# Eps of the layer norms carried by a third group of the statistics, in an eight-core attention block

## The edit

The statistics get nine columns instead of six, and one set for each value of eps. The last three columns are a third group that is written once at the start: count 0, mean 0, count times variance D * eps. The aggregate reads all nine, so that the variance it writes includes eps. The addition ahead of the power goes, with its tile and its signals, and GpSimd waits for the aggregate instead. The place of everything else in each engine's program is as it was.

```diff
-        stats, mv, vare, rstd = sb("stats", [P, T, 6]), sb("mv", [P, T, 2]), sb("vare", [P, T]), sb("rstd", [P, T])
+        stats, mv, rstd = sb("stats", [P, 2, T, 9]), sb("mv", [P, T, 2]), sb("rstd", [P, T])
...
-            def moments(t, stats_done):
-                nc.vector.bn_stats(stats[:, t, :], y[:, t, :]).then_inc(*stats_done.next(t))
-
-            def mean_var(t, mv_done):
-                nc.vector.bn_aggr(mv[:, t, :], stats[:, t, :]).then_inc(*mv_done.next(t))
-
-            def add_eps(t, eps, var_done):
-                nc.vector.tensor_scalar(vare[:, t:t + 1], mv[:, t, 1:2], eps, None, ALU.add).then_inc(*var_done.next(t))
+            def moments(t, later, stats_done):
+                nc.vector.bn_stats(stats[:, later, t, 0:6], y[:, t, :]).then_inc(*stats_done.next(t))
+
+            def mean_var(t, later, mv_done):
+                nc.vector.bn_aggr(mv[:, t, :], stats[:, later, t, :]).then_inc(*mv_done.next(t))
...
+            nc.vector.memset(stats[:, :, :, 6:8], 0.0)
+            nc.vector.memset(stats[:, 0, :, 8:9], D * l0.eps)
+            nc.vector.memset(stats[:, 1, :, 8:9], D * ca.eps).then_inc(eps_ready, 1)
             dve.wait_ge(ident_ready, 1)
...
             dve.wait_ge(mask_ready, 1)
+            dve.wait_ge(eps_ready, 1)
...
-            mean_var(0, ca.mv_done)
+            mean_var(0, 1, ca.mv_done)
             dve.wait_ge(*ca.acc_turned.at(1, 1))
             denominators(ca, 1, 1)
-            dve.wait_ge(*ca.mv_done.at(0))
-            add_eps(0, ca.eps, ca.var_done)
             dve.wait_ge(*ca.den_done.at(1, 1))
             normalise(ca, 1, 1)
...
-            mean_var(1, ff_mv)
+            mean_var(1, 1, ff_mv)
             dve.wait_ge(*ff_mv.at(1))
-            add_eps(1, 1e-5, ff_var)
             last_scaled(1)
...
-                nc.gpsimd.tensor_tensor(rstd[:, t:t + 1], vare[:, t:t + 1], neg_half[:, t:t + 1], ALU.pow
+                nc.gpsimd.tensor_tensor(rstd[:, t:t + 1], mv[:, t, 1:2], neg_half[:, t:t + 1], ALU.pow
                                         ).then_inc(*rstd_done.next(t))
...
-            pool.wait_ge(*ff_var.at(1))
+            pool.wait_ge(*ff_mv.at(1))
             root(1, ff_rstd)
```

More of the change, by code:

```diff
@@ L63 @@
         **dict.fromkeys(("q_full", "k_full", "v_full", "neg_turned", "out_full", "xnT_full", "k_out", "v_out",
-                 "negT_out", "xT_out_1", "q_out", "neg_high", "neg_low", "y_done", "stats_done", "mv_done", "var_done",
-                 "xn_done", "xT_out_0", "rstd_done", "xg_done", "xo_done"),
+                 "negT_out", "xT_out_1", "q_out", "neg_high", "neg_low", "y_done", "stats_done", "mv_done", "xn_done",
+                 "xT_out_0", "rstd_done", "xg_done", "xo_done"),
                         [(0,), (1,)]),
@@ L79 @@
         **dict.fromkeys(("q_full", "k_full", "v_full", "out_full", "xnT_full", "k_out", "v_out", "xT_out_1", "q_out",
-                 "y_done", "stats_done", "mv_done", "var_done", "xn_done", "xT_out_0", "rstd_done", "xg_done", "xo_done"),
+                 "y_done", "stats_done", "mv_done", "xn_done", "xT_out_0", "rstd_done", "xg_done", "xo_done"),
                         [(0,), (1,)]),
@@ L91 @@
         **dict.fromkeys(("q_full", "out_full", "xnT_full", "k_out", "xT_out_1", "q_out", "y_done", "stats_done",
-                 "mv_done", "var_done", "xn_done", "xT_out_0", "rstd_done", "xg_done", "xo_done"),
+                 "mv_done", "xn_done", "xT_out_0", "rstd_done", "xg_done", "xo_done"),
                         [(0,), (1,)]),
@@ L104 @@
                  (1, 4), (1, 5), (1, 6), (1, 7)],
-        **dict.fromkeys(("down_full", "ff_y", "ff_stats", "ff_mv", "ff_var", "ff_scaled", "ff_out", "ff_rstd"),
+        **dict.fromkeys(("down_full", "ff_y", "ff_stats", "ff_mv", "ff_scaled", "ff_out", "ff_rstd"),
                         [(0,), (1,)]),
@@ L147, in __init__ @@
         self.out_full, self.y_done, self.stats_done = signal("out_full"), signal("y_done"), signal("stats_done")
-        self.mv_done, self.var_done, self.rstd_done = signal("mv_done"), signal("var_done"), signal("rstd_done")
+        self.mv_done, self.rstd_done = signal("mv_done"), signal("rstd_done")
         self.xn_done, self.xnT_full = signal("xn_done"), signal("xnT_full")
@@ L225, in build @@
         zeros_ready, ident_filled, ident_ready = sem("zeros_ready"), sem("ident_filled"), sem("ident_ready")
-        mask_ready, max_ready, ones_ready, half_ready = (sem(n + "_ready") for n in ("mask", "max", "ones", "half"))
+        mask_ready, max_ready, ones_ready, half_ready, eps_ready = (sem(n + "_ready") for n in ("mask", "max", "ones", "half", "eps"))
         keep_ready, resid0_ready, beta_b2_ready = sem("keep_ready"), sem("resid0_ready"), sem("beta_b2_ready")
         up_full, gelu_done, down_full = (Signal(sem(n), ORDERS["ff"][n]) for n in ("up_full", "gelu_done", "down_full"))
-        ff_y, ff_stats, ff_mv, ff_var = (Signal(sem(n), ORDERS["ff"][n]) for n in ("ff_y", "ff_stats", "ff_mv", "ff_var"))
+        ff_y, ff_stats, ff_mv = (Signal(sem(n), ORDERS["ff"][n]) for n in ("ff_y", "ff_stats", "ff_mv"))
         ff_rstd, ff_scaled, ff_out = (Signal(sem(n), ORDERS["ff"][n]) for n in ("ff_rstd", "ff_scaled", "ff_out"))
@@ L868, in _ @@
             dve.wait_ge(*l0.y_done.at(0))
-            moments(0, l0.stats_done)
+            moments(0, 0, l0.stats_done)
             dve.wait_ge(*l0.stats_done.at(0))
-            mean_var(0, l0.mv_done)
-            dve.wait_ge(*l0.mv_done.at(0))
-            add_eps(0, l0.eps, l0.var_done)
+            mean_var(0, 0, l0.mv_done)
             dve.wait_ge(*l0.av_full.at(1, 0, 0))
@@ L896, in _ @@
             dve.wait_ge(*l0.y_done.at(1))
-            moments(1, l0.stats_done)
+            moments(1, 0, l0.stats_done)
             dve.wait_ge(*l0.stats_done.at(1))
-            mean_var(1, l0.mv_done)
-            dve.wait_ge(*l0.mv_done.at(1))
-            add_eps(1, l0.eps, l0.var_done)
+            mean_var(1, 0, l0.mv_done)
             dve.wait_ge(*sa.q_full.at(0))
@@ L942, in _ @@
             dve.wait_ge(*sa.y_done.at(0))
-            moments(0, sa.stats_done)
+            moments(0, 1, sa.stats_done)
             dve.wait_ge(*sa.stats_done.at(0))
-            mean_var(0, sa.mv_done)
-            dve.wait_ge(*sa.mv_done.at(0))
-            add_eps(0, sa.eps, sa.var_done)
+            mean_var(0, 1, sa.mv_done)
             dve.wait_ge(*sa.av_full.at(1, 1, 0))
@@ L974, in _ @@
             dve.wait_ge(*sa.y_done.at(1))
-            moments(1, sa.stats_done)
+            moments(1, 1, sa.stats_done)
             dve.wait_ge(*sa.stats_done.at(1))
-            mean_var(1, sa.mv_done)
-            dve.wait_ge(*sa.mv_done.at(1))
-            add_eps(1, sa.eps, sa.var_done)
+            mean_var(1, 1, sa.mv_done)
             dve.wait_ge(*sa.rstd_done.at(1))
@@ L1018, in _ @@
             dve.wait_ge(*ca.y_done.at(0))
-            moments(0, ca.stats_done)
+            moments(0, 1, ca.stats_done)
             dve.wait_ge(*ca.exp_done.at(1, 1, 0))
@@ L1049, in _ @@
             dve.wait_ge(*ca.y_done.at(1))
-            moments(1, ca.stats_done)
+            moments(1, 1, ca.stats_done)
             dve.wait_ge(*ca.stats_done.at(1))
-            mean_var(1, ca.mv_done)
-            dve.wait_ge(*ca.mv_done.at(1))
-            add_eps(1, ca.eps, ca.var_done)
+            mean_var(1, 1, ca.mv_done)
             dve.wait_ge(*ca.rstd_done.at(1))
@@ L1061, in _ @@
             dve.wait_ge(*ff_y.at(0))
-            moments(0, ff_stats)
+            moments(0, 1, ff_stats)
             dve.wait_ge(*ff_stats.at(0))
-            mean_var(0, ff_mv)
+            mean_var(0, 1, ff_mv)
             dve.wait_ge(*ff_mv.at(0))
-            add_eps(0, 1e-5, ff_var)
             last_scaled(0)
@@ L1074, in _ @@
             dve.wait_ge(*ff_y.at(1))
-            moments(1, ff_stats)
+            moments(1, 1, ff_stats)
             dve.wait_ge(*ff_stats.at(1))
-            mean_var(1, ff_mv)
+            mean_var(1, 1, ff_mv)
             dve.wait_ge(*ff_mv.at(1))
-            add_eps(1, 1e-5, ff_var)
             last_scaled(1)
@@ L1133, in _ @@
             last_beta()
-            pool.wait_ge(*l0.var_done.at(0))
+            pool.wait_ge(*l0.mv_done.at(0))
             root(0, l0.rstd_done)
@@ L1139, in _ @@
             shift_rows(l0, 0)
-            pool.wait_ge(*l0.var_done.at(1))
+            pool.wait_ge(*l0.mv_done.at(1))
             root(1, l0.rstd_done)
@@ L1145, in _ @@
             shift_rows(l0, 1)
-            pool.wait_ge(*sa.var_done.at(0))
+            pool.wait_ge(*sa.mv_done.at(0))
             root(0, sa.rstd_done)
@@ L1151, in _ @@
             shift_rows(sa, 0)
-            pool.wait_ge(*sa.var_done.at(1))
+            pool.wait_ge(*sa.mv_done.at(1))
             root(1, sa.rstd_done)
@@ L1155, in _ @@
             scale_rows(sa, 1)
-            pool.wait_ge(*ca.var_done.at(0))
+            pool.wait_ge(*ca.mv_done.at(0))
             root(0, ca.rstd_done)
@@ L1162, in _ @@
             shift_rows(ca, 0)
```

(4 more changed lines are left out.)

## What the kernel has to compute

```python
mu = jnp.mean(out, axis=-1, keepdims=True)
var = jnp.var(out, axis=-1, keepdims=True)
x = gamma * (out - mu) * jax.lax.rsqrt(var + 1e-6) + beta        # 16 heads of 16 before it, D = 256
...
a = mha(x, x, x, sa_wq, sa_wk, sa_wv, sa_wo, mask)
x = layer_norm(x + a, g1, be1)                                   # (x - mu) / sqrt(var + 1e-5) * g + b
a = mha(x, condition_seq, condition_seq, ca_wq, ca_wk, ca_wv, ca_wo, None)
x = layer_norm(x + a, g2, be2)
ff = jax.nn.gelu(x @ w1 + b1, approximate=False) @ w2 + b2
x = layer_norm(x + ff, g3, be3)
```

## The kernel as it stood

| | value |
|---|---|
| median of 3 runs | 90.95 us (90.8 to 100.56) |
| the profiled execution, its own time | 90.89 us |
| its span, slowest core (core 6) | 89.1 us |
| spans of the cores | 88.0 to 89.1 us |
| mean granted TensorE clock, dies 0 and 1 | 0.993, 0.998 of full speed |
| busy: TensorE matmul, VectorE, ScalarE, GpSimd | 77.3, 53.5, 39.7, 21.3 us |
| aggregate, 8 of them | 139 to 182 ns each |
| addition of eps, 8 of them | 107 to 154 ns each |
| power on GpSimd, 8 of them | 547 to 718 ns each |

### Its profile

One profiled execution on the slowest core, in us unless ns is written; L12 is line 12 of the kernel. 1 busy time (PEld: TensorE's weight loads), 2 busy tenths in 40 slices (PEclk: granted clock), 3 DMA queues, 4 the chain that ended last, 5 costly groups with the idle time before them and its releaser, 6 DMA issues.

```text
span 89.1 us, 2118 instructions; the slowest of 8 cores (88.0 to 89.1 us)
## 1 busy us (share of the span) xinstructions
PE 77.3 (87%) x901; PEld 57.2 (64%) x901; DVE 53.5 (60%) x132; ACT 39.7 (45%) x64; POOL 21.3 (24%) x37
## 2 busy tenths in 40 slices
PE   4999978995999999999999979699976999999700
PEld 1365636664775889695867767376463898999500
DVE  1003679996036987408699998789999721073170
ACT  6002021308996312496957211974792375243100
POOL 6900000193000261700000540700005620036030
PEclk9999999999999999999999999999999999999999
DMA  0989999999997000000000000000000000001001
GB/s 8 320 142 194 135 257 297 343 377 319 386 313 276 7 0 4 7 0 0 0 7 0 0 0 7 0 4 0 7 0 0 0 0 0 7 0 54 5 0 59
DMA packets 2457, 7.88 MB, mean 88 GB/s; under 512 B 272, under 2 KB 528, under 8 KB 2064
## 3 DMA queue, kind: packets, MB, share of 16 engines
q1 hardware_dynamic: 2448, 7.75, 30.0%
HBM read 7.48 MB, written 0.26 MB: 87 GB/s over the span
## 4 chain that ended last, share of the span: by engine, by line
PE 53%; DVE 19%; DMA 7%; ACT 7%; issue 6%; POOL 2%; SPq 1%; POOLq 1%; DVEq 0%
PE ps L246 52%; DMA qk<-in_qk 7%; DVE rneg L740 7%; ACT probs L576 6%; DVE probs L758 4%; DVE acc L761 2%; PE ps L249 2%; DVE context L769 1%; SPq L237 1%; POOL resid_ff L1110 1%; DVE stats L786 1%; POOLq L160 1%; POOL rstd L1102 1%; POOL xg L1106 1%; DVE ca_q L735 1%
## 5 line engine op out<-in xcount | busy, mean ns | idle before, releaser
L576 ACT ACTIVATE probs<-ps 128x1024 f32<-128x1024 f32 x24 | 23.6, 1023 | 11.9 <-PE ps L246 11.8
L1102 POOL TENSOR_TENSOR rstd<-vare,neg_half 128x1 f32<-128x1 f32 x8 | 4.8, 601 | 46.9 <-DVE vare L792 46.9
L758 DVE TENSOR_SCALAR probs<-probs 128x1024 f32<-128x1024 f32 x16 | 10.8, 689 | 3.9 <-ACT probs L576 3.9
L740 DVE TENSOR_REDUCE rneg<-ps 128x4 f32<-128x1024 f32 x8 | 9.4, 1219 | 0.9 <-PE ps L246 0.8
L246 PEld LDWEIGHTS ps<-ca_normT,w 128*128 128x128 f32 x64 | 8.3, 191 | 0.8 <-issue 0.3
L605 ACT ACTIVATE hidden<-ps,wo_pack 128x128 f32<-128x128 f32 x16 | 5.5, 366 | 7.1 <-PE ps L246 7.0
L246 PE MATMUL ps<-ca_normT,w 128*128 128x128 f32 x64 | 8.7, 276 | 0.0
L246 PE MATMUL ps<-w,hidden 128*128 128x256 f32 x32 | 8.4, 380 | 0.0
L761 DVE STREAM_TRANSPOSE acc<-ps 128x256 f32<-128x256 f32 x12 | 5.3, 442 | 4.9 <-PE ps L246 4.8
L1106 POOL TENSOR_TENSOR xg<-xn,rows 128x256 f32<-128x256 f32 x6 | 5.1, 853 | 2.9 <-DVE xn L795 2.9
L246 PEld LDWEIGHTS ps<-w,hidden 128*128 128x128 f32 x32 | 5.4, 191 | 0.4
(11 more groups left out here) (93 smaller groups left out, 134.8 us busy)
## 6 DMA issues: line engine op xcount, KB each, us to landing
w<-in_L_xattn_w SPq DMA_DIRECT2D x2, 1024.0 KB, 16.5
rows<-in_rows SPq DMA_DIRECT2D x1, 1152.0 KB, 14.0
sa_in<-in_sa_in SPq DMA_DIRECT2D x1, 768.0 KB, 12.9
ca_kv<-in_ca_kv SPq DMA_DIRECT2D x1, 512.0 KB, 12.4
xq_pack<-in_xq SPq DMA_DIRECT2D x1, 386.0 KB, 3.5
ck<-in_ck SPq DMA_DIRECT2D x1, 384.0 KB, 5.8
wo_pack<-in_wo_l SPq DMA_DIRECT2D x1, 266.5 KB, 10.3
qk<-in_qk SPq DMA_DIRECT2D x1, 256.0 KB, 6.6
```

The lines of the kernel that those rows point to most:

```text
L576: nc.scalar.activation(probs[2 * t + kt][:, 2 * p:2 * p + 2, :], ps[:, at:at + 2, :], ACT.Exp, scale=SCALE).then_inc(*ph.exp_done.next(t, ...
L740: nc.vector.tensor_reduce(rneg[:, t, half, 2 * p:2 * p + 2, :], ps[:, at:at + 2, :].rearrange("p j (e n) -> p j e n", e=EO), AX.X, ALU.max ...
L758: nc.vector.tensor_scalar(at, at, CLIP_LO, CLIP_HI, ALU.max, ALU.min).then_inc(*ph.clip_done.next(t, kt, p))
L1102: nc.gpsimd.tensor_tensor(rstd[:, t:t + 1], vare[:, t:t + 1], neg_half[:, t:t + 1], ALU.pow).then_inc(*rstd_done.next(t))
```

## Expected

The prediction took TensorE, or the joint ring of TensorE, ScalarE and VectorE, to bound most of the span, with only the last norm wholly exposed. Sum: 90.95 - 0.18 - 0.07 = 90.7 us, between 90.3 and 91.2.

## Measured

Change in run time: -0.59%.

The kernel after takes 90.5 us (median of 20 runs, 89.89 to 101.09) against 90.94 us of the kernel before (20 runs, 90.54 to 101.61). The ratio is 0.9941 with a 95% interval of 0.9915 to 0.9966, so about 0.54 us is gained (0.0059 x 90.94), between 0.3 and 0.8. The runs near 100 us, of both kernels, had one die slowed, and the ratio leaves them out.

What follows compares the result with a forecast made beforehand.

Steps and rivals of the forecast that it cites:

- The addition's slot at the end: End of the last norm: without the addition the power starts at 85.49, 0.18 us earlier, and final pass and store follow.
- The power's own duration: End of the last norm: the power on GpSimd was taken at 0.72 us, with only its start moved earlier.
- The pass that applies mean and gamma starts 0.07 us earlier and does not take the wait over: End of the last norm: the last pass's other operand comes 0.07 us earlier, so the last pass does not wait for it.
- The middle, 0.07 us: Ahead of the end: two VectorE waits for the power, 1.3 us; 0.1 us comes out if one holds TensorE; 0.07 entered.
- The addition in the first of the two feed-forward norms (79.23) counted as nothing: Feed-forward part: the addition's 0.16 us in the chain runs beside TensorE's matmuls with an issue gap behind; no gain.
- The memsets fall in idle time: Start of the kernel: three small added memsets on VectorE ahead of the first input cost nothing.
- The strongest way to the other side: Aggregate grows from 0.18 to 0.27 us, halving the end's gain; earlier powers stretch VectorE passes 0.1 us in several norms: 91.2 us.

## Looking back

### Why the prediction was right in direction and half as large as the gain

The kernel gained 0.54 us (ratio 0.9941). The main cause is the end of the last norm. From the start of the residual sum y, with which that norm begins, to the start of the last pass over the rows, the trace has 2.20 us before and 1.85 after, 0.35 less. About half of this is the addition of eps and its step. The other half is the power on GpSimd, which takes 0.55 us for 0.72: VectorE's pass that applies mean and gamma used to hold it back, and without the addition it no longer does. A further 0.21 us went in the middle, between the first transposes on TensorE and the first feed-forward norm, 0.18 of it by the self attention's two norms. Together the two stretches of the traces give 0.56 us. The prediction summed 0.18 and 0.07 us to 0.25 and gave 90.7 us; the time is 90.5 us. The number lay near because the whole effect is small: more than half of the gain was not in the sum.

- **The addition's slot at the end, 0.18 us.** Right as far as it went. The power starts 1.19 us after y for 1.38 before, 0.19 sooner.
- **The power's own duration: the step that failed.** The prediction took its 0.72 us as given and moved it. But 0.72 us was 0.55 us and a wait of 0.17: VectorE's pass that applies mean and gamma had started 0.17 us ahead, and the power ended only 0.42 us after that pass did (85.97 and 86.39). Without the addition both start nearly together (85.41 and 85.45), and the power takes 0.55 us. The trace of the kernel before held the sign: the same instruction on one column took 0.55 us in five norms, 0.63 in one and 0.72 in the two of the feed-forward part. With the change made in the two feed-forward norms alone, the power took 0.55 us and the end 1.85. With the kernel after and an addition, read by nobody, ahead of the power again, the power took 0.72 us and the end 2.20. With the kernel before and four useless additions that pushed the pass 0.08 us behind the power's start, the power took 0.55 us and the last norm ended 0.17 us sooner. With the kernel before and one of the pass's two tensors moved to PSUM, the power took 0.55 us though the pass still started 0.16 us ahead. The Trainium skill, SBUF — State Buffer, section "SBUF: two separate sides", says that VectorE and GpSimd share a port pair, and that a VectorE instruction with two SBUF inputs and a GpSimd instruction that reads SBUF exclude one another, the first to start holding the pair. The runs agree where VectorE leads by 0.16 us or more. Why the power is not held in the kernel after stays open: by the records the pass still starts 0.04 us ahead of it there, and with two useless additions in the kernel before a lead of 0.03 to 0.05 us held it, to 0.84 us.
- **The pass that applies mean and gamma starts 0.07 us earlier and does not take the wait over.** Right: it starts 1.15 us after y for 1.21. Its start against the power's was the clue not followed: 85.50 against 85.67 before, 85.41 against 85.45 after. The wait for the power ahead of the last pass fell from 0.51 to 0.19 us.
- **The middle, 0.07 us.** Right in its kind and too small: it was worth 0.21 us, of which the self attention's norms changed alone gave 0.18. The prediction said that 0.1 us comes out if one wait for the power holds TensorE, and entered 0.07 without saying how. There were two places. In tile 1 the transposes started 1.41 us after the aggregate for 1.59. ScalarE's columns behind them had started 0.04 us after the transposes' end, just as the exponentials ended (57.35); now they start 0.11 us before the exponentials' end and take 0.35 us of the chain for 0.46. In tile 0 VectorE's row normalisation took 0.28 us of the chain for 0.34. The other 0.03 us lie in the norms of l0 and cross attention.
- **The addition in the first of the two feed-forward norms (79.23) counted as nothing.** Right: from y to y of the two feed-forward tiles 6.20 us in both kernels.
- **The memsets fall in idle time.** Right: they start at 0.81, 0.84 and 0.87 us, and the mask behind them starts at 1.97 us in both kernels.
- **The strongest way to the other side, 91.2 us: a slower aggregate, and powers that stretch VectorE's passes.** Its first half was small: the aggregate grew from 0.18 to 0.20 us, not to 0.27. Its second half exists, but at a fraction of its price: the pass beside the power takes 0.51 us for 0.47, which is hidden, since the power ends later than the pass.

### What to carry to other kernels

Before an instruction's duration goes into a sum, compare its instances: where the same shape shows two durations, the longer one may hold a wait for a neighbour, and a change of start order can give it back. Where GpSimd computes a small thing on the critical path, look at what VectorE has in flight when it starts. For the pass of this kernel it helped to start it clearly after the power, or to let one of its two operands lie in PSUM. A change of 0.2 us in eight cores is below what a few timed runs resolve; distances within the chain, the same to 0.02 us on nearly all cores, resolve it.

### What the runs showed of the hardware that was not expected

- More work gave less time: four useless one-column additions cut the end from 2.20 to 2.02 us, while two of them lengthened it to 2.31.
- A small power did not hold VectorE's pass. Where the power started 0.08 us ahead, the pass beside it took 0.47 us, the same as in the kernel before, though the power runs 0.55 us; in the kernel after, where the two start within 0.04 us, the pass took 0.51. The Trainium skill, SBUF — State Buffer, section "SBUF: two separate sides", says that whichever starts first keeps the pair for the whole instruction and the other fully blocks; by that, the pass that came 0.08 us later would have been held for most of the power's 0.55 us. For a power on one column these runs disagree, and the measurement decides. A wide GpSimd instruction did hold VectorE: in the feed-forward norm of tile 0 the last pass over the rows starts 0.13 us behind GpSimd's product xg on 256 columns and takes 0.87 us, where the same pass takes 0.48 in tile 1 with nothing beside it, in every kernel here. The pair in the kernel before:

```profile
80.15 0.72 POOL L1106 TENSOR_TENSOR xg<-xn,rows 128x256 f32<-128x256 f32 x1
80.28 0.87 DVE L812 SCALAR_TENSOR_TENSOR out_rows<-xn,rstd,rows 128x256 f32<-128x256 f32 x1 [0.51 <-POOL rstd L1102]
```

- A VectorE pass over one tensor of SBUF can go with a slow GpSimd instruction too. In the self attention the clip of the exponentials, which reads and writes one tensor, starts 0.16 to 0.17 us ahead of xg, and xg takes 1.11 or 1.12 us for the 0.72 or 0.73 of the other norms, on all cores of both kernels. No run varied this pair.
- How close the race is stays open. By the records the pass starts 0.04 to 0.05 us ahead of the power in the kernel after, and the power is not held; with two useless additions it starts 0.03 to 0.05 us ahead, and the power is held. In the first the pass starts on its wait for the aggregate, in the second right behind another VectorE instruction; no run took these apart.
